# A 16-image projection, gating and group-norm kernel: smaller first loads, an earlier one-column matmul, and a reordered last image

## The chip, the cores and the metric

One core of one Trainium2 chip runs the whole program. The metric is device time in microseconds (us) of one execution; lower is better. Engine names: PE is TensorE, ACT is ScalarE, DVE is VectorE, POOL is GpSimd, SP is SyncE, which here only issues DMAs.

## What is computed

For each of 16 images of 1024 channels by 32x32 positions (1024 positions, written as a 1024x1024 matrix per image), in float32:

```python
t = einsum('oc,bchw->bohw', Wt, x); p = einsum(..., Wp, x); g = einsum(..., Wg, x)   # 512 channels each
att[k] = sum_n alpha_k * p**k * g          # k = 0, 1, 2: three numbers per image
y = sum_k att[k] * alpha_k * t**k          # elementwise
z = einsum('oc,bchw->bohw', Wz, y)         # 1024 channels
zn = (z - mean(z)) * rsqrt(var(z) + 1e-5)  # mean and variance over the whole image
out = zn * gn_w + gn_b + x
```

## The kernel before

The program has two phases. **Phase 1** goes over the 16 images and computes `p` and `g`, of which only the three `att` numbers are kept. **Phase 2** goes over them again and computes `t`, `y`, `z`, the statistics and the output. Every float32 product is made as three matmuls over a high and a low part of each operand (`three_pass`, L391 to L393): ACT casts an operand to its high part (`x_hi`, `y_hi`, `split_a`, `split_b`), DVE (for three stages of the last image POOL, L1385) subtracts it to get the low part, and PE can start when the low part is there.

The products of phase 1 and the product `Wz y` are Strassen-like: `STAGES` = 7 block products (stages j = 0 to 6), each over sums or differences of blocks. A stage of phase 1 has 4 chunks k of the contraction, with 12 matmuls of 128x512 each; a stage of `z` (`z_stage`) has 2 chunks, 24 matmuls. The product `Wt x` (`t_group(b, h)`) runs for each half h of the positions over 8 chunks, 96 matmuls. In phase 2 PE goes, for image b: `t_group(b, 1)`, z stage 0, `t_group(b + 1, 0)`, z stages 1 to 6. For the last image the z stages go 0, 2, 1, 3, 4, 5, 6 and no next `t_group` lies between.

All engines run instruction streams written out by hand, in order, with semaphores between them. Three places matter here.

**The start.** SP issues image 0's first loads: eight blocks of 256 KB (L297, L298) for stage 0, then eight loads of 512 KB (L301 to L306) of the blocks of `x` (`b12`, `b22`) and of the weights (`a22`, `a21`), with one semaphore per load. DVE makes from them, two chunks at a time, the sums of stage 1: `first_b_sum` (L865) twice, `a_sum` (L861) twice, then the low parts (L869, L856).

**The statistics in phase 2.** ACT squares image b-1's `z` rows (L730), DVE sums them and splits the sum in two (`square_sum`, L1055). During `t_group(b, 1)` PE adds the sum over the partitions with a 128x2 matmul, `stat_squares` (L441). DVE waits for it in `variance` (L1110), POOL makes the scale factors (`channel_factors`, L1312, L1315), DVE scales rows of the output (`scale`, L1140), ACT adds the bias and stores them (`finish`, L740, L742). Behind four rows of `finish` in ACT's stream stand `t_to_u(b, 1)` (L682) and on DVE `u_to_w(b, 1)` (L1009), which read `t_group(b, 1)`'s banks. PE needs those banks for `t_group(b + 1, 0)`, and waits for `w_ready` there.

**The last image.** ACT's `y_split` (L705) makes the high parts of z stage j, two casts of 128x512 each; it may start when the stage two before it in PE's order is done, since there are two slots. The loop over the stages on ACT:

```python
                for j in range(3, STAGES):
                    ...
                    if not (last and j == 3):
                        y_split(b, j, odd)
                    if last:
                        finish(b - 1, j + 1, j + 2)
                    if j in (5, 6):
                        squares(b, 2, (2 * j - 10, 2 * j - 9))
```

## Time and profile before

| | |
|---|---|
| median of 3 runs | 2605.84 us (2605.53 to 2608.23) |
| the profiled execution, its own time | 2605.14 us |
| its span in the profile | 2603.0 us |
| PE busy | 2553.6 us (98%), 11170 matmuls |
| DVE busy | 1811.1 us (70%) |
| ACT busy | 1049.1 us (40%) |
| POOL busy | 632.0 us (24%) |
| DMA, read and written | 213.92 MB and 67.11 MB, 16 engines busy 31% with the two dynamic queues |

Times below are microseconds from the start of the span. The end of a matmul in the trace is modelled, so PE's progress is read from the starts: a 128x512 matmul at full clock starts 0.23 us after the one before it, at half clock 0.43 us. Phase 1 ends near 1252 us. A row of the trace gives start, duration, engine, line, operation, what it writes and reads, and in brackets how long the engine had been idle before it and what ended that.

### The profile page before, as it was taken

The page shows a single profiled execution, that of the slowest core. Times are in us where ns is not written, and L with a number is a line of the kernel's source. Part 1 is how long each engine was busy: PE and PEld are TensorE (multiplying, and loading weights), DVE is VectorE, ACT ScalarE, POOL GpSimd, SP SyncE. Part 2 cuts the span into 40 slices and gives each one's busy share as a digit, 9 for nine tenths or more (in the row PEclk, how much of TensorE's full clock was granted, in tenths as well). Part 3 has the DMA queues.
Part 4 walks back from the last instruction along what each step waited for, and adds up shares of the span by engine and source line. Part 5 has one row for each costly group of instructions (what it writes and reads, how often), then busy time and mean ns, then how long its engine had stood idle before and what let it go on. Part 6 is the DMA issues. An engine that isn't in the chain of part 4 may idle for free.

```text
span 2603.0 us, 34963 instructions
## 1 busy us (share of the span) xinstructions
PE 2553.6 (98%) x11170; PEld 2093.8 (80%) x11170; DVE 1811.1 (70%) x2781; ACT 1049.1 (40%) x1795; POOL 632.0 (24%) x420
## 2 busy tenths in 40 slices
PE   8999999999999999999999999999999999999995
PEld 6888888888888888888888888888888878888884
DVE  8877667777666777766857666676666756676667
ACT  4222222222222222223445455455545455455554
POOL 2433223334222443321102220122102221122202
PEclk9999999999999999999999999999999999999998
DMA  4211211111111111112424533355334543355344
GB/s 146 81 47 51 65 56 56 50 47 48 64 64 48 64 48 48 48 65 81 154 82 170 194 138 132 132 183 179 130 114 163 194 144 132 131 178 178 130 146 162
DMA packets 111931, 282.66 MB, mean 109 GB/s; under 512 B 7872, under 2 KB 7872, under 8 KB 111808
## 3 DMA queue, kind: packets, MB, share of 16 engines
q1 hardware_dynamic: 94528, 218.13, 25.4%
q10 hardware_dynamic: 17280, 62.92, 6.0%
q8 instruction: 73, 1.20, 0.2%
q14 instruction: 50, 0.41, 0.0%
HBM read 213.92 MB, written 67.11 MB: 108 GB/s over the span
## 4 chain that ended last, share of the span: by engine, by line
PE 85%; DVE 6%; ACT 4%; issue 2%; ACTq 1%; POOL 1%; DMA 0%; SPq 0%; DVEq 0%; POOLq 0%
PE bank_a L391 15%; PE bank_a L393 14%; PE bank_a L392 14%; PE bank_b L391 14%; PE bank_b L393 14%; PE bank_b L392 14%; ACT fin L740 2%; DVE fin L1140 2%; DVE x_lo L1001 1%; ACTq L742 1%; ACT x_hi L665 1%; DVE split_b L869 1%; DVE flat_t L887 1%; DVE split_a L856 1%; ACT y_raw L682 0%
## 5 line engine op out<-in xcount | busy, mean ns | idle before, releaser
L869 DVE TENSOR_TENSOR split_b<-flat_t,split_b 128x512 fp32r<-128x512 f32 x448 | 407.6, 917 | 331.5 <-ACT split_b L588 331.3
L588 ACT CAST split_b<-flat_t 128x512 fp32r<-128x512 f32 x448 | 279.1, 623 | 863.6 <-PE bank_b L393 424.1
L1319 POOL TENSOR_TENSOR flat_t<-flat_t 128x512 f32<-128x512 f32 x248 | 402.8, 1645 | 779.4 <-DVE split_b L869 742.9
L391 PE MATMUL bank_a<-split_b,split_a 128*128 128x512 f32 x768 | 300.8, 392 | 6.4 <-DVE split_b L869 5.7
L391 PE MATMUL bank_b<-split_b,split_a 128*128 128x512 f32 x768 | 300.9, 392 | 2.6 <-DVE split_a L856 2.1
L392 PE MATMUL bank_b<-split_b,split_a 128*128 128x512 f32 x768 | 299.6, 390 | 0.0
L392 PE MATMUL bank_a<-split_b,split_a 128*128 128x512 f32 x768 | 299.6, 390 | 0.0
L393 PE MATMUL bank_b<-split_b,split_a 128*128 128x512 f32 x768 | 299.4, 390 | 0.0
L393 PE MATMUL bank_a<-split_b,split_a 128*128 128x512 f32 x768 | 299.3, 390 | 0.0
L1001 DVE TENSOR_TENSOR x_lo<-x_raw,x_hi 128x1024 fp32r<-128x1024 f32 x128 | 178.3, 1393 | 150.5 <-ACT x_hi L665 150.3
L1347 POOL TENSOR_TENSOR y_raw<-y_raw 128x512 f32<-128x512 f32 x120 | 199.5, 1693 | 311.2 <-DVE y_raw L1009 248.5
L887 DVE SCALAR_TENSOR_TENSOR flat_t<-flat_t 128x512 f32<-128x512 f32 x192 | 238.9, 1281 | 0.1
L740 ACT ACTIVATE fin<-fin,gnb 128x1024 f32<-128x1024 f32 x116 | 133.8, 1154 | 195.5 <-DVE fin L1140 182.7
L391 PE MATMUL bank_b<-x_hi,w_hi 128*128 128x512 f32 x512 | 202.5, 395 | 7.8 <-DVE y_raw L1009 6.5
L705 ACT CAST y_hi<-y_raw 128x512 fp32r<-128x512 f32 x224 | 128.1, 621 | 199.6 <-PE bank_a L393 95.7
L1312 POOL TENSOR_TENSOR st<-st 128x1 f32<-128x1 f32 x16 | 8.9, 555 | 821.8 <-DVE st L1110 821.8
L391 PE MATMUL bank_a<-x_hi,w_hi 128*128 128x512 f32 x512 | 202.1, 395 | 5.2 <-DVE y_raw L1009 4.8
L665 ACT CAST x_hi<-x_raw 128x1024 fp32r<-128x1024 f32 x128 | 134.7, 1053 | 177.8 <-PE bank_a L393 98.2
L393 PE MATMUL bank_b<-x_hi,w_lo 128*128 128x512 f32 x512 | 199.9, 390 | 0.0
L392 PE MATMUL bank_b<-x_lo,w_hi 128*128 128x512 f32 x512 | 199.6, 390 | 0.0
L393 PE MATMUL bank_a<-x_hi,w_lo 128*128 128x512 f32 x512 | 199.6, 390 | 0.0
L392 PE MATMUL bank_a<-x_lo,w_hi 128*128 128x512 f32 x512 | 199.5, 390 | 0.0
(143 smaller groups left out, 5013.2 us busy)
## 6 DMA issues: line engine op xcount, KB each, us to landing
x_raw<-in_x_dram SPq DMA_DIRECT2D x132, 512.0 KB, 4.0
flat_t<-in_x_dram SPq DMA_DIRECT2D x61, 1024.0 KB, 4.9
fin<-in_x_dram SPq DMA_DIRECT2D x120, 512.0 KB, 4.9
out_dram<-fin ACTq DMA_DIRECT2D x116, 512.0 KB, 3.0
flat_t<-in_x_dram SPq DMA_DIRECT2D x4, 512.0 KB, 9.0
flat_t<-in_wpg_t_dram SPq DMA_DIRECT2D x4, 512.0 KB, 9.8
z_sb<-in_wt_t_dram SPq DMA_DIRECT2D x4, 512.0 KB, 5.0
z_sb<-in_wz_t_dram SPq DMA_DIRECT2D x4, 512.0 KB, 6.6
```

Of the source, the lines that this page charges most:

```text
L391: nc.tensor.matmul(bank, hi_w, hi_x, start=first, stop=False, skip_group_check=resumed)
L392: nc.tensor.matmul(bank, hi_w, lo_x, start=False, stop=False, skip_group_check=resumed)
L393: return nc.tensor.matmul(bank, lo_w, hi_x, start=False, stop=last, skip_group_check=resumed)
L588: nc.scalar.copy(b_hi[:, k, :], flat_t[:, 4 * B_FROM[j] + k, :]).then_inc(b_hi_ready, 1)
L665: nc.scalar.copy(x_hi[:, at:at + 2, :], x_raw[:, q % 2, :, :]).then_inc(x_hi_ready, 1)
L705: nc.scalar.copy(y_hi[:, slot, :], y_from(j, odd)[:, k, :]).then_inc(y_hi_ready, 1)
L740: nc.scalar.activation(row, row, ACT.Identity, bias=gnb[:, m:m + 1]).then_inc(fin_done, 1)
L869: nc.vector.tensor_tensor(b_lo[:, k, :], flat_t[:, 4 * B_FROM[j] + k, :], b_hi[:, k, :].bitcast(FP32), ALU.subtract).then_inc(b_lo_ready, 1)
L887: nc.vector.scalar_tensor_tensor(out=tmp_b[:, n, :], in0=p_in, scalar=1.0, in1=g_in, op0=ALU.mult, op1=ALU.mult, accum_out=att_part[:, ord ...
L1001: nc.vector.tensor_tensor(x_lo[:, at:at + 2, :], x_raw[:, q % 2, :, :], x_hi[:, at:at + 2, :].bitcast(FP32), ALU.subtract).then_inc(x_lo_r ...
L1319: nc.gpsimd.tensor_tensor(d, i0, i1, op).then_inc(b_summed, 1)
L1347: nc.gpsimd.tensor_tensor(dst[:, k, :], in0[:, k, :], in1[:, k, :], ALU.subtract).then_inc(y_summed, 1)
```

## The change

Four edits, and what follows from them:

1. The eight loads of 512 KB become sixteen of 256 KB, in the order `b12`, `b22`, `a22`, `a21` for chunk 0, then chunk 1, and so on, each with its own semaphore. DVE's sums of stage 1 go chunk by chunk, each behind its own loads. ACT's waits follow.
2. `stat_squares` stands behind chunk 4 of `t_group(b, 1)` instead of chunk 5.
3. In the last image, `y_split(b, 2)` moves on ACT ahead of `finish(b - 1, 0, 4)`, and on DVE ahead of `variance(b - 1)`.
4. In the last image's loop on ACT, step j makes the high parts of stage j + 1, ahead of that step's `finish`.

```diff
-            for c, sems in ((0, (b12_early, a22_early, b22_early, a21_early)),
-                            (2, (b_landed[R12], a22_landed, b_landed[R22], a21_landed))):
-                sp.dma_start(flat_t[:, 4 * R12 + c:4 * R12 + c + 2, :],
-                             x_v[0, :, c:c + 2, HALF:HW]).then_inc(sems[0], 16)
...
+            for k in range(KB):
+                sp.dma_start(flat_t[:, 4 * R12 + k, :], x_v[0, :, k, HALF:HW]).then_inc(b12_early[k], 16)
+                sp.dma_start(flat_t[:, 4 * R22 + k, :], x_v[0, :, KB + k, HALF:HW]).then_inc(b22_early[k], 16)
+                sp.dma_start(a22_raw[:, k, :], wpg_v[:, KB + k, 1, :]).then_inc(a22_early[k], 16)
+                sp.dma_start(a21_raw[:, k, :], wpg_v[:, k, 1, :]).then_inc(a21_early[k], 16)
...
-                    if squares_bank is not None and k == 5:
+                    if squares_bank is not None and k == 4:
...
                 elif j == 1:
-                    if isinstance(b, int) and b == 0:
-                        act.wait_ge(b_summed, 2 * (k - k % 2) + 3 + k % 2)
-                    else:
-                        act.wait_ge(b_summed, 16 * b + 2 * k + 2)
+                    act.wait_ge(b_summed, 16 * b + 2 * k + 2)
...
-                if not last:
+                if last:
+                    y_split(b, 2, odd)
+                else:
                     split_x(b + 1, 0, 0)
                 if not first:
                     finish(b - 1, 0, 4)

                 t_to_u(b, 1, odd)
                 if last:
-                    y_split(b, 2, odd)
                     copy_z1(b, odd)
...
-                    if not (last and j == 3):
+                    if not last:
                         y_split(b, j, odd)
-                    if last:
+                    else:
+                        if j + 1 < STAGES:
+                            y_split(b, j + 1, odd)
                         finish(b - 1, j + 1, j + 2)
...
+                            for k in range(KB):
+                                dve.wait_ge(b12_early[k], 16)
+                                dve.wait_ge(b_lo_ready, k + 1)
+                                first_b_sum(R11, R12, R11, k)
+                                dve.wait_ge(b22_early[k], 16)
+                                dve.wait_ge(b_summed, 2 * k + 1)
+                                first_b_sum(RT, R22, R11, k)
+                                dve.wait_ge(a22_early[k], 16)
+                                dve.wait_ge(a21_early[k], 16)
+                                a_sum(s1_raw, a21_raw, a22_raw, k, ALU.add, s1_summed)
+                                dve.wait_ge(s1_summed, k + 1)
+                                a_sum(s2_raw, s1_raw, a11_raw, k, ALU.subtract)
+                                b_split(b, 1, k)
+                                a_split(s2_raw, 1, (k,))
...
                 else:
+                    if last:
+                        for k in range(KZ):
+                            y_split(b, 2, k, odd)
                     variance(b - 1, odd)
                     scale(b - 1, 0, 2)
```

On DVE at the start, before, the first two chunks (L865 are the block sums, L861 the weight sums, L869 and L856 the low parts):

```order
L865 TENSOR_TENSOR flat_t<-flat_t 128x512 [waits b_lo_ready,b12_early]
L865 TENSOR_TENSOR flat_t<-flat_t 128x512 [waits b_lo_ready]
L865 TENSOR_TENSOR flat_t<-flat_t 128x512 [waits b_summed,b22_early]
L865 TENSOR_TENSOR flat_t<-flat_t 128x512 [waits b_summed]
L861 TENSOR_TENSOR sums_a<-flat_t 128x512 [waits a21_early,a22_early]
L861 TENSOR_TENSOR sums_b<-sums_a,flat_t 128x512 [waits s1_summed]
L869 TENSOR_TENSOR split_b<-flat_t,split_b 128x512 [waits b_hi_ready]
L856 TENSOR_TENSOR split_a<-sums_b,split_a 128x512 [waits a_hi_ready]
```

And with the change, the first chunk and the head of the second (the lines are shifted by two):

```order
L863 TENSOR_TENSOR flat_t<-flat_t 128x512 [waits b_lo_ready,b12_early0]
L863 TENSOR_TENSOR flat_t<-flat_t 128x512 [waits b_summed,b22_early0]
L859 TENSOR_TENSOR sums_a<-flat_t 128x512 [waits a21_early0,a22_early0]
L859 TENSOR_TENSOR sums_b<-sums_a,flat_t 128x512 [waits s1_summed]
L867 TENSOR_TENSOR split_b<-flat_t,split_b 128x512 [waits b_hi_ready]
L854 TENSOR_TENSOR split_a<-sums_b,split_a 128x512 [waits a_hi_ready]
L863 TENSOR_TENSOR flat_t<-flat_t 128x512 [waits b_lo_ready,b12_early1]
```

Four block sums in a row have become two per chunk, and the first low part of stage 1's weights stands behind five instructions instead of seven.

On ACT in the last image's loop, before (L740 and L742 are `finish`, L705 the high parts, L730 the squares):

```order
L740 ACTIVATE x_raw<-x_raw,gnb 128x1024 [waits fin_scaled]
L742 DMA out_dram<-x_raw 128x1024 [waits fin_done]
L705 CAST y_hi<-y_raw 128x512 [waits z_done,y_summed]
L705 CAST y_hi<-y_raw 128x512 [waits y_summed]
...
L730 ACTIVATE squared,square_part<-z_last 128x512 [waits z_squared,var_summed,z_read]
L730 ACTIVATE squared,square_part<-z_last 128x512 [waits z_squared,z_read]
L705 CAST y_hi<-y_raw 128x512 [waits z_done,w_ready]
L705 CAST y_hi<-y_raw 128x512 [waits w_ready]
L740 ACTIVATE y_raw<-y_raw,gnb 128x1024 [waits fin_scaled]
```

And with the change:

```order
L700 CAST y_hi<-y_raw 128x512 [waits z_done,y_summed]
L700 CAST y_hi<-y_raw 128x512 [waits y_summed]
L735 ACTIVATE x_raw<-x_raw,gnb 128x1024 [waits fin_scaled]
L737 DMA out_dram<-x_raw 128x1024 [waits fin_done]
...
L700 CAST y_hi<-y_raw 128x512 [waits z_done,w_ready]
L700 CAST y_hi<-y_raw 128x512 [waits w_ready]
L735 ACTIVATE y_raw<-y_raw,gnb 128x1024 [waits fin_scaled]
L737 DMA out_dram<-y_raw 128x1024 [waits fin_done]
L725 ACTIVATE squared,square_part<-z_last 128x512 [waits z_squared,var_summed,z_read]
```

The casts of stage 4 have passed `finish` of row 4, and those of stage 6 have passed `finish` of row 6 and two squares.

## Rows read from the trace of the kernel before

**Rows 1.** Who PE waited for, whole span: total us, times, longest

```profile
PE bank_a L391 <- POOL y_lo L1385: 7.8, 2, 3.9
PE bank_b L391 <- DVE y_raw L1009: 6.5, 7, 1.1
...
PE bank_a L391 <- DVE y_raw L1009: 4.8, 7, 0.7
```

**Rows 2.** Timeline, PE, stages 1 and 2 of image 0, and later

```profile
23.78 0.39 PE L393 MATMUL bank_b<-split_b,split_a 128*128 128x512 f32 x1
26.22 0.68 PE L391 MATMUL bank_b<-split_b,split_a 128*128 128x512 f32 x1 [2.06 <-DVE split_a L856]
...
33.43 0.39 PE L391 MATMUL bank_a<-split_b,split_a 128*128 128x512 f32 x1
...
57.63 0.47 PE L391 MATMUL bank_a<-split_b,split_a 128*128 128x512 f32 x1 [0.61 <-DVE flat_t L887]
```

**Rows 3.** Timeline, DVE, the sums and low parts of stage 1

```profile
15.55 0.69 DVE L861 TENSOR_TENSOR sums_a<-flat_t 128x512 f32<-128x512 f32 x1
...
18.27 0.68 DVE L861 TENSOR_TENSOR sums_a<-flat_t 128x512 f32<-128x512 f32 x1
18.98 0.69 DVE L861 TENSOR_TENSOR sums_b<-sums_a,flat_t 128x512 f32<-128x512 f32 x1
...
20.97 2.49 DVE L865 TENSOR_TENSOR flat_t<-flat_t 128x512 f32<-128x512 f32 x4
...
28.79 2.49 DVE L861 TENSOR_TENSOR sums_a<-flat_t 128x512 f32<-128x512 f32 x4
```

**Rows 4.** Stretches of the start: us, busy by engine, PEclk, DMA share, GB/s

```profile
0.00:4.00 4.00, 0.00 (x0) 0.00 (x0) 0.23 (x1) 1.85 (x2) 0.59 (x10) 1.00 0.57 145
...
6.00:10.00 4.00, 4.00 (x12) 3.10 (x12) 2.61 (x4) 3.02 (x5) 0.00 (x0) 1.00 1.05 402
```

**Rows 5.** Timeline, PE, one middle image of phase 2

```profile
1442.04 0.16 PE L441 MATMUL bank_a<-st_split,ones_r 128*128 128x2 f32 x1
...
1452.81 0.39 PE L393 MATMUL bank_a<-y_hi,wz_split 128*128 128x512 f32 x1
1454.27 0.50 PE L391 MATMUL bank_b<-x_hi,w_hi 128*128 128x512 f32 x1 [1.07 <-DVE y_raw L1009]
1454.61 0.39 PE L392 MATMUL bank_b<-x_lo,w_hi 128*128 128x512 f32 x1
```

**Rows 6.** Timeline, DVE and ACT, the same image

```profile
1435.17 0.16 DVE L1055 TENSOR_TENSOR st_split<-st,st_split 128x1 fp32r<-128x1 f32 x1
1437.87 1.23 DVE L1001 TENSOR_TENSOR x_lo<-x_raw,x_hi 128x1024 fp32r<-128x1024 f32 x1 [2.54 <-ACT x_hi L665]
...
1442.23 1.05 ACT L665 CAST x_hi<-x_raw 128x1024 fp32r<-128x1024 f32 x1 [4.39 <-PE bank_b L393]
1445.24 1.15 ACT L740 ACTIVATE fin<-fin,gnb 128x1024 f32<-128x1024 f32 x1 [1.96 <-DVE fin L1140]
```

**Rows 7.** Timeline, PE, the last image's z stages 2 and 6

```profile
2540.16 0.50 PE L391 MATMUL bank_a<-y_hi,wz_split 128*128 128x512 f32 x1 [2.45 <-DVE y_lo L1018]
...
2578.20 0.50 PE L391 MATMUL bank_a<-y_hi,wz_split 128*128 128x512 f32 x1 [3.87 <-POOL y_lo L1385]
```

**Rows 8.** Timeline, ACT, POOL and DVE, the last image

```profile
2557.68 1.14 ACT L705 CAST y_hi<-y_raw 128x512 fp32r<-128x512 f32 x2 [0.47 <-ACT x_raw L740]
...
2574.67 3.47 POOL L1385 TENSOR_TENSOR y_lo<-y_raw,y_hi 128x512 fp32r<-128x512 f32 x2 [10.20 <-ACT y_hi L705]
...
2575.03 1.99 DVE L1140 SCALAR_TENSOR_TENSOR y_raw<-z_sb,scale_a,y_raw 128x1024 f32<-128x1024 f32 x1
...
2577.05 1.15 ACT L740 ACTIVATE y_raw<-y_raw,gnb 128x1024 f32<-128x1024 f32 x1 [1.94 <-DVE y_raw L1140]
...
2586.36 0.63 ACT L730 ACTIVATE squared<-z_last 128x512 f32<-128x512 f32 x1 [0.45 <-DVE z_last L1047]
...
2587.12 0.17 DVE L1101 TENSOR_REDUCE st<-square_part 128x1 f32<-128x17 f32 x1 [0.79 <-ACT squared L730]
```

More of the change, by code:

```diff
@@ L168, in rbf_nonlocal_block @@
         SET_A, SET_B = banks
-        a22_landed, a21_landed, a12_landed = (sem(name) for name in ("a22_landed", "a21_landed", "a12_landed"))
+        a12_landed = sem("a12_landed")
         b_landed = [sem(f"b_landed{i}") for i in range(4)]
@@ L173, in rbf_nonlocal_block @@
         b_first = [sem(f"b_first{k}") for k in range(KB)]
-        a22_early, a21_early, b12_early, b22_early = (
-            sem(name) for name in ("a22_early", "a21_early", "b12_early", "b22_early"))
+        a22_early, a21_early = ([sem(f"{name}{k}") for k in range(KB)] for name in ("a22_early", "a21_early"))
+        b12_early, b22_early = ([sem(f"{name}{k}") for k in range(KB - 1)] + [b_landed[at]]
+                                for name, at in (("b12_early", R12), ("b22_early", R22)))
         w_landed = [sem(f"w_landed{s}") for s in range(SLICES)]
@@ L298, in _ @@
                 sp.dma_start(flat_t[:, 4 * R11 + k, :], x_v[0, :, k, 0:HALF]).then_inc(b_first[k], 16)
-            for c, sems in ((0, (b12_early, a22_early, b22_early, a21_early)),
-                            (2, (b_landed[R12], a22_landed, b_landed[R22], a21_landed))):
-                sp.dma_start(flat_t[:, 4 * R12 + c:4 * R12 + c + 2, :],
-                             x_v[0, :, c:c + 2, HALF:HW]).then_inc(sems[0], 16)
-                sp.dma_start(a22_raw[:, c:c + 2, :], wpg_v[:, KB + c:KB + c + 2, 1, :]).then_inc(sems[1], 16)
-                sp.dma_start(flat_t[:, 4 * R22 + c:4 * R22 + c + 2, :],
-                             x_v[0, :, KB + c:KB + c + 2, HALF:HW]).then_inc(sems[2], 16)
-                sp.dma_start(a21_raw[:, c:c + 2, :], wpg_v[:, c:c + 2, 1, :]).then_inc(sems[3], 16)
+            for k in range(KB):
[3 more added lines that the diff above has]
+                sp.dma_start(a21_raw[:, k, :], wpg_v[:, k, 1, :]).then_inc(a21_early[k], 16)
             sp.dma_start(a12_raw, wpg_v[:, KB:KX, 0, :]).then_inc(a12_landed, 16)
@@ L624, in pg_image @@
                             a_split(s3_raw, 3)
-                            act.wait_ge(a22_early, 16)
-                            act.wait_ge(a22_landed, 16)
+                            for k in range(KB):
+                                act.wait_ge(a22_early[k], 16)
                             a_split(a22_raw, 5)
@@ L941, in pg_image @@
                         if j == 0:
-                            for c, b12, b22, a22, a21 in (
-                                    (0, b12_early, b22_early, a22_early, a21_early),
-                                    (2, b_landed[R12], b_landed[R22], a22_landed, a21_landed)):
-                                dve.wait_ge(b12, 16)
-                                for k in (c, c + 1):
-                                    dve.wait_ge(b_lo_ready, k + 1)
-                                    first_b_sum(R11, R12, R11, k)
-                                dve.wait_ge(b22, 16)
-                                for k in (c, c + 1):
-                                    dve.wait_ge(b_summed, 2 * c + k - c + 1)
-                                    first_b_sum(RT, R22, R11, k)
-                                dve.wait_ge(a22, 16)
-                                dve.wait_ge(a21, 16)
-                                for k in (c, c + 1):
-                                    a_sum(s1_raw, a21_raw, a22_raw, k, ALU.add, s1_summed)
-                                    dve.wait_ge(s1_summed, k + 1)
-                                    a_sum(s2_raw, s1_raw, a11_raw, k, ALU.subtract)
-                                    b_split(b, 1, k)
-                                    a_split(s2_raw, 1, (k,))
+                            for k in range(KB):
+                                dve.wait_ge(b12_early[k], 16)
[11 more added lines that the diff above has]
+                                a_split(s2_raw, 1, (k,))
                             for k in range(KB):
@@ L1237, in body @@
                 if last:
-                    for k in range(KZ):
-                        y_split(b, 2, k, odd)
                     mean_sum(b)
```

## Prediction

> **What bounds the kernel now.** I read the page first (PE busy 98% of the span), then the list of whom PE waited for, then the timeline around each of those waits. The reader is to see that a kernel with PE at 98% can only gain where PE stands still, or at its two ends. PE waits in three places. In phase 2 it waits 14 times for DVE's `u_to_w` (L1009), 6.5 + 4.8 = 11.3 us [rows 1]. In the last image it waits twice 3.9 us for POOL's low parts [rows 1] and 2.45 us for DVE's [rows 7], and behind PE's last product there is a serial tail. In image 0 it waits 2.06 us for DVE's second pair of chunks [rows 2]. The change has one edit for each place.
>
> **Image 0.** Before, DVE could make the first sum of the weights only at 15.55 [rows 3], when the twelfth load had landed, 4 MB in all. Now 3 MB are enough for chunk 0. The rate is that of the eight blocks already in use: 402 GB/s [rows 4], so 256 KB each 0.65 to 0.7 us, and the missing 1 MB brings the sum from 15.55 to about 12.9. After it DVE goes at its own pace. Before, one chunk's weight sums and low parts took 20.97 - 18.27 = 2.70 us, and the block sums 2.49 / 4 = 0.62 us each [rows 3]. The second block sum of a chunk now waits for the first directly, as the second weight sum does (18.98 - 18.27 = 0.71), so a chunk takes 2.70 + 0.71 + 0.60 = 4.0 us. From 12.9: chunk 0 is through at 15.6, chunks 1, 2, 3 at 19.6, 23.6, 27.6. The loads of chunk 3 are all there by about 21. DVE then begins the four sums that follow at 27.6 instead of 28.79 [rows 3]: **1.2 us earlier**.
>
> PE wins more at first. Chunk 2 is ready at 23.7, when PE comes to it (23.78 + 0.23), so the 2.06 us go, and with them the stretch behind them in which the granted clock was at the lower of its two levels (1.2 GHz; the matmul at 26.22 lasts 0.68 instead of 0.39 [rows 2]). Chunk 3 is late next, ready at 27.7 where PE arrives at 26.5. Stage 1 then ends near 30.5 instead of 33.43 [rows 2]. But stage 2's operands come from DVE and ACT, which are only 1.2 us ahead, and PE still waits for DVE as late as 57.63 [rows 2]. What PE has beyond 1.2 us it gives back there. So -1.2; the bounds are 0 (DVE gains nothing, its chunks cost more than the earlier start) and -4.3 (all of the gap, 26.22 - 23.78 - 0.23 = 2.2, and about 2.1 of slow matmuls behind it).
>
> A page speaks against this edit. Here eight 256 KB loads in a row moved at 402 GB/s [rows 4]. The Trainium skill (DMA: Bandwidth & Descriptors, Measured) says to batch loads to 1 MiB or more for 75% of peak. By that rule the sixteen small loads would be slower than the eight they replace; the row has them at full rate with many queued, and the row decides. The rule stands among the rivals.
>
> **The middle images.** The small matmul at 1442.04 [rows 5] moves ahead by one chunk, 12 x 0.227 = 2.7 us, to 1439.3. Its input is ready at 1435.17 + 0.16 [rows 6], 4.0 us before that, so PE doesn't wait. DVE is done with what stands ahead of `variance` at 1437.87 + 1.23 = 1439.1 [rows 6], so it goes on 2.7 us earlier, and POOL's factors and DVE's scaled rows with it; the row for `finish` is there at 1442.5. ACT is late next: its cast of the next image's `x` still waits for chunk 5, and ends at 1442.23 + 1.05 = 1443.3 [rows 6]. So `finish` starts at 1443.3 instead of 1445.24: **1.9 us**, and with it `t_to_u` and `u_to_w`, since ACT does its four rows back to back. PE would need them 1454.27 - 1452.81 - 0.23 = 1.23 us earlier [rows 5]. 1.9 is more than 1.23, so the wait goes, and it is the longest kind (longest 1.1, the others 0.7 [rows 1]). Each crossing gives more than the wait listed: 1.23 instead of 1.07, and the next matmul starts after 0.34 instead of 0.23 [rows 5], together 0.27 on top. 14 crossings: 11.3 + 14 x 0.27 = **15.1 us**. All other work of the image hangs on PE or on this chain, so it comes earlier too. Bounds: -11.3 (the waits alone) and -16.
>
> **The last image.** Edit 3 takes two low parts from behind `u_to_w` on DVE and puts them where DVE waited for the small matmul. They delay `variance` there by 1.3 us of its 2.7, nothing else. Z stage 2 then follows stage 0 at once: 2.45 + 0.16 = 2.6 us, starting at 2537.55 instead of 2540.16 [rows 7]. With 24 x 0.227 = 5.44 us per stage the next start at 2543.1, 2548.6, 2554.0 (stage 4), 2559.5 and 2564.9 (stage 6). Edit 4: the casts of stage 4 no longer wait for a `finish` as those at 2557.68 did [rows 8], but for the slot, at 2548.6; two casts and two low parts on POOL of 3.47 / 2 = 1.7 us each [rows 8] are done by 2553. Stage 5's are ready at 2559 (its first, all that PE needs at once, at 2557.3), stage 6's at 2563.5 to 2564. So both waits of 3.9 us and the slow clock behind them go.
>
> The end is not PE's, though. Stage 5 ends at 2564.9, DVE reads it (0.7) and scales the last row (1.28; the 1.99 at 2575.03 [rows 8] ran beside POOL), so ACT's last `finish` is at 2566.95 instead of 2577.05 [rows 8]. Ten squares follow it as before and the wait of 0.45 for DVE [rows 8] goes: 10.1 + 0.45 = **10.5 us**; the sum at 2587.12 [rows 8] comes at 2576.6, and what follows is unchanged. The image's own rows of x are reloaded earlier too, since the stores are. Bounds: -6 (the casts late for one stage, some 4 us back) and -12.6 (7.8 + 2.45 and the clock).
>
> **Sum.** 1.2 + 15.1 + 10.5 = 26.8. From the execution's own 2605.14 that is 2578.3; the median of the runs is 0.7 higher, so 2579.0.
>
> **Rivals.**
> 1. *The middle waits stay*, because something else than the small matmul holds `finish` (reloads of the output rows, or ACT). For: PE's share of idle is tiny and several chains end close together. Against: `finish` is idle 1.96 us waiting for DVE [rows 6]. Then 2605.8 - 1.2 - 10.5 = 2594. Chance 0.06.
> 2. *The tail gives half*: POOL's last low parts have only about 1 us to spare, and a late pair costs a wait and the clock again. 2605.8 - 1.2 - 15.1 - 5.5 = 2584. Chance 0.10.
> 3. *The small loads are slow.* If the sixteen blocks moved at the 145 GB/s of the first 4 us [rows 4], 4 MB would take 29 us from about 10, and chunk 3 would be through at 43 instead of 28.8: +14. 2605.8 + 14 - 25.6 = 2594. This is the DMA page's rule at its worst. Chance 0.03.
> 4. *Slower than before*: PE runs in order, so the small matmul at chunk 4 holds PE if its input is late. That input has 4.0 us to spare [rows 5, 6]. If PE's shorter idle time let ACT's squares fall behind so that it came later than now by more than 4.0 + 1.8 = 5.8 us, the 15 crossings would cost over 26.8 and undo everything; 8 us late would cost 15 x 4 = 60, and 2639. Chance 0.02.
>
> **The numbers.** The forecast itself has 0.79. About 5 us, 0.2%, is what a measurement of this kernel can tell from no change. All cases but the last are faster by more than that: 0.95 faster, 0.03 within 0.2% (pieces of several rivals together), 0.02 slower. The range takes the bounds of the three terms, not all at one end: low 2605.8 - 32 = 2574; high 2605.8 - 17.5 = 2588 (rival 2 is in it, 1 and 3 are out).
>
> **What would show it.** Right: PE's waits for L1009 are gone from the list and the small matmul stands one chunk earlier without a wait; `finish` follows ACT's cast at once; in image 0 one wait of about 1.2 us before chunk 3 and one of 1.5 us before stage 2, at full clock; in the last image no wait for POOL, and ACT's squares the last thing before the sum. Wrong: waits on the small matmul itself (rival 4), waits for L1009 of the same length (rival 1), a wait for a DMA on DVE in image 0 of more than about 1 us (rival 3), or a wait for POOL before stage 6 (rival 2).

## The result, and the profile after

| | before | after |
|---|---|---|
| median | 2605.78 us (2605.53 to 2608.23, 4 runs) | 2574.4 us (2573.24 to 2574.62, 4 runs) |
| ratio | | 0.9877, 95% interval 0.9859 to 0.9894 |
| profiled execution: own time, span | 2605.14, 2603.0 us | 2574.18, 2572.2 us |

The kernel is 31.4 us faster; the two profiled executions differ by 30.8 us in span. The forecast was 26.8 us. The direction and the three places were right. One term, the middle images, was too small, and that put the result at the low end of the range, 2574 to 2588 us: the median of 2574.4 lies 0.4 us above that end, and the ratio 0.9877 times the forecast's 2605.84 gives 2573.8, 0.2 us below it. (The ratio compares all the runs; the two medians alone would give 0.9880.)

The list of whom PE waited for, after (in total, times, longest, us):

```profile
engine line waited for: us in total, times, longest us
PE bank_a L389 <- DVE split_b L867: 8.0, 2, 6.8
PE bank_a L439 <- DVE st_split L1048: 7.5, 1, 7.5
PE bank_b L389 <- DVE x_lo L994: 0.9, 1, 0.9
PE bank_a L389 <- DVE flat_t L885: 0.6, 1, 0.6
PE bank_b L389 <- DVE flat_t L873: 0.2, 1, 0.2
```

The line numbers have moved: `u_to_w` is now L1002, DVE's low part of `x` L994, `y_split` on ACT L700, `finish` L735, `stat_squares` L439. The 14 waits for `u_to_w` and both for POOL [rows 1] are gone, and so is the 2.45 us for `y_lo` [rows 7]. The 7.5 us before L439 are the serial tail: PE has nothing left to do there.

Image 0, DVE's weight sums (L859) and block sums (L863):

```profile
13.02 0.69 DVE L859 TENSOR_TENSOR sums_a<-flat_t 128x512 f32<-128x512 f32 x1
15.74 1.48 DVE L863 TENSOR_TENSOR flat_t<-flat_t 128x512 f32<-128x512 f32 x2
...
23.95 1.48 DVE L863 TENSOR_TENSOR flat_t<-flat_t 128x512 f32<-128x512 f32 x2
...
28.05 2.49 DVE L859 TENSOR_TENSOR sums_a<-flat_t 128x512 f32<-128x512 f32 x4
```

PE in the same stretch:

```profile
6.77 0.77 PE L389 MATMUL bank_a<-split_b,split_a 128*128 128x512 f32 x1 [6.77 <-DVE split_b L867]
...
32.56 0.47 PE L389 MATMUL bank_a<-split_b,split_a 128*128 128x512 f32 x1 [1.18 <-DVE split_b L867]
...
56.88 0.47 PE L389 MATMUL bank_a<-split_b,split_a 128*128 128x512 f32 x1 [0.60 <-DVE flat_t L885]
```

The first weight sum comes at 13.02, forecast 12.9. A chunk takes 4.1 us (15.74 to 23.95 is two), forecast 4.0. The four sums begin at 28.05 instead of 28.79 [rows 3], forecast 27.6. The 2.06 us of [rows 2] are gone. What is left before stage 2 is a distance of 1.57 us between two starts (the matmul before starts at 30.99), so a stop of 1.34; the forecast was 1.5. The last wait of [rows 2], 57.63, now stands at 56.88: 0.75 us earlier, not 1.2.

A middle image, the same as in [rows 5, 6]. PE at the small matmul and at the crossing into `t_group(b + 1, 0)`:

```profile
1437.54 0.40 PE L391 MATMUL bank_b<-x_hi,w_lo 128*128 128x512 f32 x1
1437.78 0.16 PE L439 MATMUL bank_a<-st_split,ones_r 128*128 128x2 f32 x1
1437.80 0.48 PE L389 MATMUL bank_b<-x_hi,w_hi 128*128 128x512 f32 x1
...
1451.28 0.39 PE L391 MATMUL bank_a<-y_hi,wz_split 128*128 128x512 f32 x1
1451.50 0.39 PE L389 MATMUL bank_b<-x_hi,w_hi 128*128 128x512 f32 x1
```

ACT around it:

```profile
1440.82 1.06 ACT L660 CAST x_hi<-x_raw 128x1024 fp32r<-128x1024 f32 x1 [4.52 <-PE bank_b L391]
1441.78 1.15 ACT L735 ACTIVATE fin<-fin,gnb 128x1024 f32<-128x1024 f32 x1
...
1449.26 2.79 ACT L677 ACTIVATE y_raw<-bank_b,coef 128x512 f32<-128x512 f32 x4 [0.97 <-ACT fin L735]
```

The small matmul doesn't wait (its input is ready at 1433.63 + 0.16). `finish` follows the cast without idle time, as forecast. At the crossing (1451.28 to 1451.50) the starts are 0.22 apart: no stop, where [rows 5] had 1.46.

The tail: DVE, then POOL and ACT at the end of the sum of squares.

```profile
2555.59 0.17 DVE L1094 TENSOR_REDUCE st<-square_part 128x1 f32<-128x17 f32 x1 [3.82 <-ACT squared L725]
...
2555.99 0.78 DVE L1048 TENSOR_TENSOR st_split<-st,st_split 128x1 fp32r<-128x1 f32 x1
```

```profile
2555.64 1.12 POOL L1385 TENSOR_SCALAR fin<-fin,gnb 128x1024 f32<-128x1024 f32 x1 [4.07 <-DMA fin<-in_x_dram]
```

```profile
2545.89 1.16 ACT L735 ACTIVATE y_raw<-y_raw,gnb 128x1024 f32<-128x1024 f32 x1 [2.25 <-DVE y_raw L1133]
...
2556.88 2.37 ACT L845 ACTIVATE x_raw<-x_raw,gnb 128x1024 f32<-128x1024 f32 x2 [1.32 <-DMA x_raw<-in_x_dram]
```

The sum comes at 2555.59 instead of 2587.12 [rows 8], 31.53 us earlier. The small DVE operation behind it (L1048) then takes 0.78 us, where the same operation takes 0.16 in a middle image. It runs beside POOL's row of 2555.64. So 0.7 us are lost at the end of this execution. That depends on when POOL's load lands: in no3, k3 and load128 (below), whose order in the tail is the same but for edit 3 in no3, POOL's row starts at least 3 us before this operation and the operation takes 0.16.

**Where the time comes from**, by the start of the same matmul in both traces: 0.74 us when phase 1 ends; 21.18 us when the last image begins, so 20.4 us in the 14 crossings; and 31.53 us at the sum, so 10.35 us in the last image; less 0.7 behind it. 0.74 + 20.4 + 10.35 - 0.7 = 30.8. The forecast's terms were 1.2, 15.1 and 10.5. The middle term is the one to explain.

A second stop of PE, which no list of waits shows, stands in the kernel before. PE there, before the seventh chunk of `t_group(b + 1, 0)`:

```profile
1470.65 0.39 PE L393 MATMUL bank_b<-x_hi,w_lo 128*128 128x512 f32 x1
1471.12 0.50 PE L391 MATMUL bank_b<-x_hi,w_hi 128*128 128x512 f32 x1
1471.46 0.39 PE L392 MATMUL bank_b<-x_lo,w_hi 128*128 128x512 f32 x1
```

and the low part that it needs, on DVE:

```profile
1469.01 2.06 DVE L1001 TENSOR_TENSOR x_lo<-x_raw,x_hi 128x1024 fp32r<-128x1024 f32 x1 [0.18 <-ACT x_hi L665]
```

The starts are 0.47 and then 0.34 us apart instead of 0.23 twice. That is a stop of 0.35 us, and 12 images have one, 0.3 to 0.36 us each, 4.0 us in all. There is no bracket on the row: the modelled end of the matmul before (1470.65 + 0.39 = 1471.04) covers all but 0.08 us. DVE's low part ends at 1471.07, 0.19 after PE is due at 1470.88. It runs beside POOL:

```profile
1468.31 3.91 POOL L1347 TENSOR_TENSOR y_raw<-y_raw 128x512 f32<-128x512 f32 x2 [4.39 <-DVE y_lo L1018]
```

In the trace of the kernel before, this DVE operation takes 1.22 us in the 84 of 128 cases in which POOL is idle, and 2.06 here and at the same place of the 11 other images. With 1.22 it would end 0.65 us before PE is due. So the stop needs both, a late start on DVE and POOL's sums beside it; that is an estimate from these rows, and no run here takes POOL's sums away. After the change the low part is ready in time, though it still takes 2.05. PE and DVE there:

```profile
1467.73 0.39 PE L391 MATMUL bank_b<-x_hi,w_lo 128*128 128x512 f32 x1
1467.95 0.44 PE L389 MATMUL bank_b<-x_hi,w_hi 128*128 128x512 f32 x1
1468.23 0.39 PE L390 MATMUL bank_b<-x_lo,w_hi 128*128 128x512 f32 x1
```

```profile
1465.80 2.05 DVE L994 TENSOR_TENSOR x_lo<-x_raw,x_hi 128x1024 fp32r<-128x1024 f32 x1 [0.18 <-ACT x_hi L660]
```

It ends at 1467.85, 0.10 us before PE begins the chunk. The Trainium skill (Perfetto Trace Analysis, Optimization Strategy) says to find the gaps between slices on the engine and what they wait for. Here that rule all but misses the stop: matmul rows last 0.39 us and start 0.23 us apart, so a stop of 0.24 leaves a gap of 0.08. The starts decide.

### The profile page after: what moved, and what is told of

Same layout as the page of the kernel before. It is cut to its first block, busy times and chain, and to the rows that moved or that the text cites. A ratio compares the mean times of both kernels' runs of the same rounds, so it can differ in the third digit from the quotient of the medians.

```text
span 2572.2 us, 34978 instructions
## 1 busy us (share of the span) xinstructions
PE 2539.4 (99%) x11170; PEld 2093.6 (81%) x11170; DVE 1801.5 (70%) x2781; ACT 1048.7 (41%) x1795; POOL 620.1 (24%) x420
## 4 chain that ended last, share of the span: by engine, by line
PE 93%; DVE 5%; issue 1%; ACT 1%; DMA 0%; DVEq 0%; SPq 0%; ACTq 0%; POOL 0%; POOLq 0%
PE bank_a L389 16%; PE bank_b L389 16%; PE bank_a L391 16%; PE bank_a L390 16%; PE bank_b L391 15%; PE bank_b L390 15%; DVE flat_t L885 1%; DVE split_b L867 1%; DVE split_a L854 0%; DVE flat_t L873 0%; ACT squared L725 0%; DMA flat_t<-in_x_dram 0%; DVE sums_a L859 0%; DVE x_lo L994 0%; DVE y_raw L1133 0%
## 5 line engine op out<-in xcount | busy, mean ns | idle before, releaser
L994 DVE TENSOR_TENSOR x_lo<-x_raw,x_hi 128x1024 fp32r<-128x1024 f32 x128 | 184.2, 1439 | 161.8 <-ACT x_hi L660 161.6
L1341 POOL TENSOR_TENSOR y_raw<-y_raw 128x512 f32<-128x512 f32 x120 | 185.7, 1580 | 339.0 <-DVE y_raw L1002 259.4
L700 ACT CAST y_hi<-y_raw 128x512 fp32r<-128x512 f32 x224 | 128.0, 620 | 210.0 <-PE bank_a L391 102.6
L735 ACT ACTIVATE fin<-fin,gnb 128x1024 f32<-128x1024 f32 x116 | 133.7, 1152 | 155.3 <-DVE fin L1133 123.0
```

The lines of the kernel that those rows point to most:

```text
L700: nc.scalar.copy(y_hi[:, slot, :], y_from(j, odd)[:, k, :]).then_inc(y_hi_ready, 1)
L735: nc.scalar.activation(row, row, ACT.Identity, bias=gnb[:, m:m + 1]).then_inc(fin_done, 1)
L994: nc.vector.tensor_tensor(x_lo[:, at:at + 2, :], x_raw[:, q % 2, :, :], x_hi[:, at:at + 2, :].bitcast(FP32), ALU.subtract).then_inc(x_lo_r ...
L1341: nc.gpsimd.tensor_tensor(dst[:, k, :], in0[:, k, :], in1[:, k, :], ALU.subtract).then_inc(y_summed, 1)
```

## The experiments

In the expectations, theory A is what the two traces say: the earlier small matmul alone removes both of PE's stops in the middle images, some 20 us. The other letters are the alternatives that the expectation itself names. "Earlier" below is by starts of the same matmul, since runs differ in when PE begins (below). Each group ran on one chip with the kernel before beside it: mid, head, tail and fin3 (before: 2606.35 us), k2, k3, load128 and tail4 (2606.47), no3, stop2, reload and order7 (2605.8), with 15 or 16 runs of the kernel before each. The changed kernel's own pair is the one in the table above, so a difference between it and a kernel here is taken across groups.

### Each part alone

**mid**: the kernel before with edit 2 only.

```diff
-                    if squares_bank is not None and k == 5:
+                    if squares_bank is not None and k == 4:
                         stat_squares(b - 1, squares_bank)
```

> The kernel before with the second edit alone: the small matmul of the squares behind the fifth chunk. Theory A (a second, unlisted stop): this edit alone carries 20 us, because it removes the 14 waits at the start of the next t_group (16.0 us with the slow starts behind them) and also 12 stops of about 0.36 us before that group's seventh chunk, which the list of waits doesn't show. Expected 20 us faster than before, ratio 0.992. Rival B (the forecast's size was right, the rest comes from an interaction with the other edits): 15 us faster, ratio 0.994.

Measured: 2581.58 us (2581.2 to 2582.03), ratio 0.9906 [0.989, 0.9921]. Over the 14 crossings PE gains 20.9 us, and both stops are gone; the list of PE's waits has no row for L1009. Of the last image it has this one:

```profile
PE bank_a L391 <- POOL y_lo L1385: 7.8, 2, 3.9
```

This is the main reading: one line of code gives 2606.35 - 2581.58 = 24.8 us, where the whole change gives 31.4 in its own pair and lies 32.0 below the median of this group. It also takes the wait of 2.45 us before z stage 2 of the last image, which the forecast had given to edit 3; the waits for POOL stay.

**head**: the kernel before with edit 1 only (its diff is that of the loads, the sums and ACT's waits in the change).

```diff
-            for c, sems in ((0, (b12_early, a22_early, b22_early, a21_early)),
...
+            for k in range(KB):
+                sp.dma_start(flat_t[:, 4 * R12 + k, :], x_v[0, :, k, HALF:HW]).then_inc(b12_early[k], 16)
```

> The kernel before with the first edit alone: image 0's loads in sixteen blocks of 256 KB and its sums chunk by chunk. Theory (DVE sets the pace of image 0 after stage 1): 0.7 to 1.2 us faster than before, although PE's 2.06 us wait and the half-clock stretch behind it are gone; ratio 0.9995 to 0.9997. Rival (PE keeps what it wins in stage 1): 3 to 4 us faster, ratio 0.9986.

Measured: 2606.26 us (11 runs, 2604.48 to 2609.32), ratio 0.9999 [0.999, 1.0008]. The first weight sum starts at 13.75, the four sums at 28.79, as in the kernel before. PE waits 0.91 us before chunk 2 and 1.09 before chunk 3 instead of 2.06 once, and has gained nothing when image 0 ends. By itself the edit is worth less than this measurement can tell; the rival's 3 to 4 us lie outside the interval, which ends at 2.6 us.

```profile
13.75 0.69 DVE L856 TENSOR_TENSOR sums_a<-flat_t 128x512 f32<-128x512 f32 x1 [0.34 <-DMA flat_t<-in_wpg_t_dram]
...
28.79 1.89 DVE L856 TENSOR_TENSOR sums_a<-flat_t 128x512 f32<-128x512 f32 x3
```

**tail**: edits 3 and 4 only. **tail4**: edit 4 only. The cut of the diff is the part on ACT that both have.

```diff
-                    if not (last and j == 3):
+                    if not last:
                         y_split(b, j, odd)
-                    if last:
+                    else:
+                        if j + 1 < STAGES:
+                            y_split(b, j + 1, odd)
                         finish(b - 1, j + 1, j + 2)
```

> The kernel before with edits three and four alone, the last image's order. Theory (the tail is set by ACT's last finish and the ten squares behind it): the sum of squares comes 10.3 us earlier, and 9.5 to 10.3 us are left at the end; ratio 0.996. Rival (the tail's gain hangs on the other edits): under 8 us.

> The kernel before with edit four alone, the casts of stage j + 1 in step j, and the cast of stage 2 where it was. Theory: the wait before z stage 2 (2.45 us) stays, the two waits for POOL (3.9 us each) go; the sum of squares comes 10.3 - 2.6 = 7 to 8 us earlier than before, ratio 0.997. Rival (the tail's end hangs on PE's start of stage 2 alone): 2 to 3 us.

Measured: tail 2596.27 us (2595.46 to 2598.11), ratio 0.9961 [0.9948, 0.9975]; tail4 2599.22 us (2597.29 to 2602.26), ratio 0.9971 [0.9959, 0.9982]. With both edits the sum of squares comes 9.3 us earlier than PE's place ahead of the last image would give; with edit 4 alone 6.0 us. The waits for POOL are gone in both. The 2.4 us before z stage 2 stay in tail4 and are gone in tail. So edit 4 gives 6 us of the tail (7.25 by medians), and edit 3 some 3, on a kernel without edit 2. The 6.0 is under the 7 to 8 expected. In tail4, eight matmuls behind the 2.45 us wait start 0.43 us apart, where the profile of the kernel before has 0.23 behind the same wait; that is 1.6 us, and it belongs to the run and not to the edit.

**no3**: the changed kernel without edit 3 (ACT's half of the diff; DVE's low parts move back in the same way).

```diff
-                if last:
-                    y_split(b, 2, odd)
-                else:
+                if not last:
                     split_x(b + 1, 0, 0)
...
                 if last:
+                    y_split(b, 2, odd)
                     copy_z1(b, odd)
```

> The changed kernel without edit three (the cast and the low parts of z stage 2 of the last image back where they were). Theory (edits two and three take away the same wait: with the small matmul one chunk earlier, u_to_w and what follows it on DVE come early enough, as in the run with edit two alone, where PE's start of stage 2 came 2.6 us earlier): within 0.5 us of the changed kernel. Rival (the forecast's account, edit three is worth 2.6 us): 2.6 us slower than the changed kernel.

Measured: 2574.89 us (2573.57 to 2575.46), ratio 0.9879 [0.9863, 0.9894], the same as with all four edits. The list of its waits has no row for `y_lo`. Edits 2 and 3 remove the same wait, and either is enough. That is also why the parts don't add up: 24.8 + 10.1 + 0.1 = 35.0 against 32.0 (31.4 in the changed kernel's own pair), and this wait, counted twice, is 2.6 of the difference.

### What sets the crossing

**fin3**: the kernel before, the fourth of the four `finish` rows moved behind `t_to_u` on ACT. The small matmul stays where it was.

```diff
-                    finish(b - 1, 0, 4)
+                    finish(b - 1, 0, 4 if last else 3)
 
                 t_to_u(b, 1, odd)
+                if not first and not last:
+                    finish(b - 1, 3, 4)
```

> The kernel before, small matmul still behind the sixth chunk, but in every image except the last ACT's fourth finish row stands behind t_to_u instead of ahead of it. Theory A (ACT's four finish rows ahead of t_to_u set the wait at the crossing; the small matmul only starts them late): t_to_u comes one finish row, 1.8 us, earlier, more than the 1.23 us that PE lacks, so the 14 waits for u_to_w go: 14 to 20 us faster than before, the stop before the seventh chunk may stay, since ACT's casts of x come no earlier. Rival C (it is the small matmul's own place among PE's chunks that costs): no change, the waits stay.

Measured: 2590.25 us (2589.89 to 2591.51), ratio 0.994 [0.9926, 0.9953]. The 14 waits for `u_to_w` are gone, 17.0 us over the crossings. So ACT's rows of `finish` ahead of `t_to_u` set that wait, as the forecast had it. The stop before the seventh chunk is gone too, and a new one stands before the third (PE, then DVE, then ACT):

```profile
1457.97 0.39 PE L393 MATMUL bank_b<-x_hi,w_lo 128*128 128x512 f32 x1
1458.54 0.50 PE L391 MATMUL bank_b<-x_hi,w_hi 128*128 128x512 f32 x1 [0.18 <-DVE x_lo L1003]
```

```profile
1456.18 2.30 DVE L1003 TENSOR_TENSOR x_lo<-x_raw,x_hi 128x1024 fp32r<-128x1024 f32 x1 [2.01 <-ACT x_hi L665]
```

```profile
1453.31 1.16 ACT L740 ACTIVATE fin<-fin,gnb 128x1024 f32<-128x1024 f32 x1
...
1455.10 1.06 ACT L665 CAST x_hi<-x_raw 128x1024 fp32r<-128x1024 f32 x1 [0.62 <-ACT fin L740]
```

The moved row delays the next cast of `x`. The stops of this kind are 0.45 us in every second image and 0.15 in the others, 3.6 us in 12 images; the crossings fall short of the changed kernel's 20.4 by 3.4.

**stop2**: the kernel before, with the fifth output row (`scale` on DVE, `finish` on ACT) moved behind the last chunks of `x`, which came too late for PE (DVE's half of the diff; ACT's is alike).

```diff
                     split_x(b + 1, 0, 2)
-                    if not first:
-                        scale(b - 1, 4, 5)
                     for k in range(KZ):
                         y_split(b, 1, k, odd)
                     split_x(b + 1, 0, 3)
+                    if not first:
+                        scale(b - 1, 4, 5)
```

> The kernel before, with the fifth output row of each image (scale on DVE, finish on ACT) behind the casts and low part of the last pair of x chunks instead of ahead of them. Theory A: the unlisted stop before the seventh chunk of the next t_group comes from those two rows, so it goes (12 times 0.36 us) and the 14 waits for u_to_w stay: 4 us faster than before, ratio 0.9985. Rival D (the stop hangs on the crossing wait ahead of it, for instance on POOL's sums beside DVE): no change.

Measured: 2604.7 us (11 runs, 2602.91 to 2606.63), ratio 0.9994 [0.9985, 1.0003]. Over the crossings PE gains 2.1 us, not 4. The stop before the seventh chunk is gone in all 12 images, and the crossing waits are as before. In each of these images 0.1 to 0.2 us of it comes back 48 matmuls later, at z stage 1 (PE, then DVE):

```profile
1815.11 0.39 PE L393 MATMUL bank_a<-y_hi,wz_split 128*128 128x512 f32 x1
1815.42 0.50 PE L391 MATMUL bank_b<-y_hi,wz_split 128*128 128x512 f32 x1
1815.75 0.40 PE L392 MATMUL bank_b<-y_lo,wz_split 128*128 128x512 f32 x1
```

```profile
1814.66 0.69 DVE L1009 SCALAR_TENSOR_TENSOR y_raw<-bank_b,y_raw 128x512 f32<-128x512 f32 x1 [4.02 <-ACT y_raw L682]
```

Starts of 0.31 and 0.33 us there, where the kernel before has 0.23: `finish` now stands nearer to `t_to_u` and delays the read of `t_group(b + 1, 0)`'s banks. So the stop is real and was worth 4.0 us, it hangs on the output row ahead of the chunk (beside POOL, as above), and a move of that row alone gives about half of it back, most of it at the next bank. The gain of 2.1 us is by starts; the interval of the measured times includes no change.

### The place of the small matmul

**k3** and **k2**: the changed kernel with the small matmul behind the fourth and behind the third chunk.

```diff
-                    if squares_bank is not None and k == 4:
+                    if squares_bank is not None and k == 2:
```

> The changed kernel with the small matmul behind the fourth chunk. Its input has about 1.3 us to spare there. Theory (DVE takes the result no earlier, since the low part of x stands ahead of the variance; ACT's cast of the next x, gated by the sixth chunk, holds finish anyway): within 1 us of the changed kernel, 31 us faster than before. Rival (still more of the middle hangs on how early the small matmul stands): some us faster than the changed kernel.

> The changed kernel with the small matmul behind the third chunk instead of the fifth. Its input is ready about 1.3 to 1.5 us after that chunk ends (with 4.0 us to spare behind the fifth). Theory (PE runs in order and stands at the small matmul until its input is there, the rival that the prediction gave for a slower result): a wait of 1.3 to 1.5 us in each of 15 images, and nothing gained by DVE, which has its own work ahead of the variance: 18 to 22 us slower than the changed kernel, so some 10 us faster than before. Rival (the input comes early enough, or the wait is made up later in the image): same as the changed kernel.

Measured: k3 2574.81 us (2573.89 to 2575.34), ratio 0.9875 [0.9858, 0.9891], as the changed kernel. k2 2607.53 us (10 runs, 2606.47 to 2611.63), ratio 1.0005 [0.9996, 1.0015], which is 33 us slower than the changed kernel. In k2 PE waits for DVE's sum in all 15 images (the first row's eighth time, 7.3 us, is the tail):

```profile
PE bank_a L439 <- DVE st_split L1048: 21.7, 8, 7.3
PE bank_b L439 <- DVE st_split L1048: 10.9, 8, 1.4
```

```profile
1434.10 0.39 PE L391 MATMUL bank_b<-x_hi,w_lo 128*128 128x512 f32 x1
1435.84 0.27 PE L439 MATMUL bank_a<-st_split,ones_r 128*128 128x2 f32 x1 [1.35 <-DVE st_split L1048]
1435.98 0.48 PE L389 MATMUL bank_b<-x_hi,w_hi 128*128 128x512 f32 x1
```

This is the forecast's rival 4 brought about on purpose: PE runs in order, and a late input of a tiny matmul stops all behind it. Again the list says less than the starts do: 1.35 us listed, 1435.98 - 1434.10 = 1.88 us between two large matmuls, which in the changed kernel is 0.26. The expectation of 18 to 22 us was too low. Ten images lose 1.6 us each as above, but in five PE waits 2.3 us and loses 2.6, since the sum comes a microsecond later there, and in two of these the next eight matmuls start 0.43 us apart, 1.6 us more each: 16.4 + 13 + 3.2 = 32.6. Why the sum comes later in five images stays open.

### The size of the first loads

**load128**: the changed kernel, twelve of the sixteen loads of 256 KB as two of 128 KB each.

```diff
+            def in_halves(dst, src, done, k):
+                for n0 in (0, 256) if k < KB - 1 else (0,):
+                    n1 = n0 + 256 if k < KB - 1 else HALF
+                    sp.dma_start(dst[:, n0:n1], src[:, n0:n1]).then_inc(done, 16)
```

> The changed kernel with twelve of the sixteen 256 KB loads of image 0 (chunks 0 to 2) made as two loads of 128 KB each. Theory (many loads are queued, so the rate of about 400 GB/s holds at this size): the first weight sum starts within 0.5 us of 13.0, total within 0.7 us of the changed kernel. Rival (each small load has a fixed price, as the DMA page's measured table has it): the sums of chunk 0 come 2 us or more later, and the total is 2 to 8 us longer.

Measured: 2574.32 us (2574.08 to 2574.6), ratio 0.9874 [0.9858, 0.9891].

```profile
13.64 0.69 DVE L864 TENSOR_TENSOR sums_a<-flat_t 128x512 f32<-128x512 f32 x1 [0.32 <-DMA flat_t<-in_wpg_t_dram]
```

The first weight sum is at 13.64, between the 13.02 of the changed kernel and head's 13.75. Halving the loads costs nothing that shows in the time. The rate is another matter. It is the last number of each row; the first two rows are the changed kernel's, the third is load128's:

```profile
6.00:10.00 4.00, 3.23 (x8) 2.61 (x9) 3.13 (x5) 2.90 (x5) 0.00 (x0) 1.00 1.05 400
10.00:24.00 14.00, 14.00 (x59) 11.48 (x58) 13.31 (x22) 4.55 (x8) 0.00 (x0) 1.00 1.05 382
10.00:24.00 14.00, 14.00 (x61) 11.53 (x60) 12.98 (x21) 4.83 (x8) 0.00 (x0) 1.00 1.02 319
```

Blocks of 256 KB lose nothing against those of 512 KB: the kernel before moved 381 GB/s from 10 to 24 us. Those of 128 KB moved 319, a sixth less. It does not reach the time because DVE doesn't need the rate: it waits for a load only once, 0.32 us at the first weight sum, and then takes 4.1 us for a chunk of 1 MB. The Trainium skill (DMA: Bandwidth & Descriptors, Measured) asks for loads of 1 MiB or more for 75% of peak, in a table of DMAs issued from GpSimd. Here, with many loads queued from SP, 256 KB each kept 382 to 400 GB/s, so the trace does not bear the rule out for this size; the step down at 128 KB goes its way.

### A better version

**reload**: the changed kernel; the last image's loads of its first four rows of `x` wait for one store less, and the stores of the rows behind them have semaphores of their own. **order7**: reload, and on ACT the last row of `finish` behind the squares of stages 2 and 4.

```diff
-                    sp.wait_ge(out_landed[slot], 16 * (b * (MZ // NFIN) + n // NFIN))
+                    early = isinstance(b, int) and b == LAST
+                    sp.wait_ge(out_landed[slot], 16 * (b * (MZ // NFIN) + n // NFIN - (1 if early else 0)))
...
-                        finish(b - 1, j + 1, j + 2)
+                            finish(b - 1, j + 1, j + 2)
...
                 squares(b, 4)
-                if not last:
+                if last:
+                    finish(b - 1, MZ - 1, MZ)
+                else:
                     squares(b, 5)
```

> The changed kernel, with the last image's first four rows of x loaded as soon as the store that last used their buffer has landed, instead of one store later (the stores of rows 4 to 7 of the image before signal semaphores of their own). Theory (one of POOL's row additions beside DVE's split of the sum of squares costs 0.6 us at the end, 0.78 instead of 0.16): POOL is done before, 0.5 to 1 us faster than the changed kernel. Rival: no change.

> As the run with the earlier reload, and in the last image ACT's last finish row stands behind the squares of stages 2 and 4 instead of ahead of most of them. Theory (ACT stood idle for 2.25 us before that row with squares to do, and the chain of finish and squares sets the sum of squares): the sum comes 2 to 2.5 us earlier, 2.5 to 3 us faster than the changed kernel, about 2571.5. Rival (the row's store then comes so late that the reload behind it ends last): under 1 us faster, with a wait of ACT or DVE for the last rows of x.

Measured: reload 2573.51 us (2573.1 to 2573.68), ratio 0.9872 [0.9857, 0.9887]; order7 2572.4 us (2572.18 to 2572.57), ratio 0.9868 [0.9853, 0.9883]. The tail of order7:

```profile
2554.76 0.17 DVE L1098 TENSOR_REDUCE st<-square_part 128x1 f32<-128x17 f32 x1 [1.25 <-ACT squared L727]
...
2555.15 0.16 DVE L1052 TENSOR_TENSOR st_split<-st,st_split 128x1 fp32r<-128x1 f32 x1
```

```profile
2543.42 6.90 POOL L1389 TENSOR_SCALAR fin<-fin,gnb 128x1024 f32<-128x1024 f32 x4
```

POOL's four rows now run long before the sum, and DVE's small operation takes 0.16 instead of 0.78. The same holds for reload. That this is what makes reload 0.9 us faster than the changed kernel is not shown: no3, k3 and load128 have the 0.16 too, with medians of 2574.3 to 2574.9. ACT does eight squares where it would have waited for the last scaled row, and the sum comes 1.7 us earlier than in reload after PE's own shift is taken off, where 2 to 2.5 was expected. The gain, 2.0 us on the changed kernel by medians, is small, but order7's slowest run (2572.57) lies under the changed kernel's fastest (2573.24). It is the fastest kernel tried.

## Why the prediction was right, and where it was wrong

**Where it failed: the middle images, "15.1 us" and its bound of 16.** The waits at the crossings were priced rightly, by starts: six crossings at 1.3 us, six at 1.0 and two at some 0.65 make the 15 us, and mid and the changed kernel show them gone. The step that failed is the assumption that this was all the time that PE stood still there. The forecast took its places from the list of waits, and the list has nothing of the second stop, 4.0 us in 12 images. The sentence "All other work of the image hangs on PE or on this chain, so it comes earlier too" was true and gave no price to it. Another 0.9 us lies in starts a little over 0.23 us apart behind the crossings: the first 16 matmuls behind each carry 16.03 us over the 14, not 15.1. 15.1 + 4.0 + 0.9 = 20.0, measured 20.4; the last 0.4 is spread over the images. With this term right the sum would have been 32.1 and the forecast 2573.7.

The bound of 16 was worse than the forecast, and it is what put the result at the very end of the range. It was set without a row behind it, while the row that would have moved it was in the trace.

**The cause in the middle** held as forecast: the small matmul doesn't wait, `finish` starts at the cast's end, the crossing wait goes. fin3 shows the same from the other side, with no edit on PE.

**Image 0, 1.2 us.** The pace was right, 4.1 against 4.0 us a chunk, and the start right to 0.1 us; 0.1 per chunk adds up to 0.45. Measured 0.74 in this pair of traces. Over all profiles here, six kernels with the old loads (before among them) have PE behind image 0 on average 0.65 us later than the profile of before (0 to 1.56 later), and the eight with the new loads 0.44 us earlier (0.19 later to 1.3 earlier). So the edit is worth about 1.1 us. That is under what a pair of medians can tell, as head shows. What PE had beyond it was given back at stage 2 and later, as forecast. The separate stop before chunk 3 did not show, since PE began 1.1 us later in that run; where PE began as early as in the profile of before (head, no3, load128, reload), the list has it, 1.1 us against the 1.2 of the forecast.

**The last image, 10.5 us**, measured 10.35 (9.5 to 10.1 in no3, k3, load128 and reload). The last `finish` starts at 2545.89, 31.16 - 21.18 = 10.0 us earlier than PE's own shift explains (forecast 10.1). PE's waits for POOL went, and ACT's squares bound the end. Right in size, but edit 3 has no part in it once edit 2 is there (no3). "What follows is unchanged" was off by 0.7 us in this execution, and right in those where POOL's row does not meet the small operation.

**The rivals.** Rival 1 (middle waits stay) fell with the first list. Rival 2 (half of the tail) fell: stages 5 and 6 don't wait. Rival 3 (small loads slow) fell with the rate from 10 to 24 us, 382 GB/s against 381 before. Rival 4 (PE held by the small matmul) does not happen at chunk 4 or 3, and does two chunks further ahead, where it costs 33 us. The margin of 4.0 us that the forecast read off the rows holds for the image that it read and nine more: two chunks are 5.4 us, 1.4 more than it, and PE's row in k2 lists 1.35. In the other five images the margin in the changed kernel is 2.9 to 3.0 us, in k3 0.2 to 0.4, and k2 lists 2.3. One image had been taken for all 15.

## What to carry to other kernels

Where PE is at 98%, price its stops by the distance of starts over the whole stretch (here 96 matmuls of a group), not by the list of waits: that list misses stops which the modelled ends of the matmuls cover, and here those were a fifth of what the middle images gained (4.0 of 20.4 us). When a chain shared by ACT and DVE moves earlier, look at each later operand that comes off it and is due within a few tenths of a us; and when a stop is cured by moving one row, look at the next bank, where part of it came back. Two edits can remove the same wait, so run the change without each one before crediting it. A margin read in one image of a loop isn't that of all: look at every image before leaning on it.

## What the runs showed of the hardware

- **The start varies by 2.6 us.** PE's first matmul lies between 5.6 and 8.2 us in the profiles of these kernels, whatever their edits. The first weight sum varies too: 15.55 to 17.10 with the old loads (six profiles), 12.48 to 13.94 with the new ones (eight). The two don't move in step (in no3 and head PE starts at 5.61 and 5.58, and the sum at 12.64 and 13.75). A difference of 1 or 2 us between two single profiles says nothing until this is taken off.
- **A tiny DVE operation took 3.5 to 6 times as long beside POOL.** In the 14 profiles the split of a sum (`st_split`, 128x1, L1048 in the changed kernel) runs 448 times. In the 212 cases that overlap an operation of POOL it took 0.56 to 1.00 us, in the 236 others 0.16, without exception. In the changed kernel and in tail one of them (0.78 and 1.00) stands on the path that sets the end.
- **The same holds for a large one.** The low part of `x` (128x1024) took 1.22 us without POOL and up to 2.06 beside it in the kernel before, and that is part of the second stop.
- **What the clock did after a wait.** From 24 to 33 us the mean granted clock was 0.81 in the kernel before, in tail and in fin3, where PE had waited 1.8 to 2.1 us for DVE in that stretch. It was 1.00 in mid, tail4 and stop2, which have the same code there and waited 0.5 to 0.8. But the same wait isn't always followed by the same clock: behind the 2.45 us before z stage 2 of the last image, starts are 0.23 us apart in the kernel before, and eight of them 0.43 in tail4. Rows at the lower level start 0.43 us apart, the others 0.23. The Trainium skill (TensorE: Matmul & The Clock Gate, Wait — 56ns, not 53.3ns?) gives 0.4267 us at 1.2 GHz and 0.2157 at 2.4 GHz for this width. The first agrees with the trace; for the second these fp32 passes show 0.227, 5% more, and the measurement decides.
